# High and low parts for the second half's C product in an S5 and feed-forward block

## The diff under test

The second half's C product becomes three float32r matmuls for each float32 one. ScalarE rounds `c_gated` to `c_hi` in its steps 0 and 1, and the states to `z_hi` in its steps 4 and 5, behind waits for the states. GpSimd subtracts to get `c_lo` and `z_lo`, between its subtractions for w1. TensorE does all real parts first, when `z_lo[:, 0]` is there, then all imaginary ones, when `z_lo[:, 1]` is. Here `STATES_SECOND_AT` is 0, `W1_AHEAD` is 4, and `product` is the helper that the feed-forward uses, seen above.

```diff
--- before.py
+++ after.py
@@ -139,6 +139,8 @@
         c_nat, = overlaid(("c_nat", [P, KD, 2, STATES]))
         u2 = sb("u2", [P, KD, HTOK])
         c_gated = sb("c_gated", [P, 2, D])
+        c_hi, c_lo = sb("c_hi", [P, 2, D], F32R), sb("c_lo", [P, 2, D], F32R)
+        z_hi, z_lo = sb("z_hi", [P, 2, HTOK], F32R), sb("z_lo", [P, 2, HTOK], F32R)
         x = sb("x", [P, TILES, D])
         y = sb("y", [P, TILES, D])
         u_hi = sb("u_hi", [P, KD, TOK], F32R)
@@ -218,6 +220,7 @@
         pre_b_done, prefix_summed = sem("pre_b_done"), sem("prefix_summed")
         scanned, states_ready, minus_im_ready = sem("scanned"), sem("states_ready"), sem("minus_im_ready")
         c_done = sem("c_done")
+        c_hi_done, c_split, z_hi_done, z_split = (sem(n) for n in ("c_hi_done", "c_split", "z_hi_done", "z_split"))
         y_normed, y_turned, u2_copied, u2_hi_done, u2_late_hi_done, u2_lo_done = (
             sem(n) for n in ("y_normed", "y_turned", "u2_copied", "u2_hi_done", "u2_late_hi_done", "u2_lo_done"))
         w1_hi_done, w1_split, w2_hi_done, w2_split = (
@@ -514,6 +517,14 @@
                 split_w1(f)
             for f in range(W1_AHEAD, FT):
                 split_w1(f)
+                step = f - W1_AHEAD
+                if step < 2:
+                    pool.wait_ge(c_hi_done, step + 1)
+                    sub(c_lo[:, step], c_gated[:, step], c_hi[:, step].bitcast(F32)).then_inc(c_split, 1)
+                if step in (STATES_SECOND_AT + 4, STATES_SECOND_AT + 5):
+                    part = step - STATES_SECOND_AT - 4
+                    pool.wait_ge(z_hi_done, part + 1)
+                    sub(z_lo[:, part], z[:, 2 + part, half(1)], z_hi[:, part].bitcast(F32)).then_inc(z_split, 1)
 
             pool.wait_ge(ff_row_ready, 16)
             pool.wait_ge(b2_loaded, 16)
@@ -766,12 +777,15 @@
                     w1_low(step + 1)
                 w2_products(step - LAG)
                 if step == C_SECOND_AT:
-                    pe.wait_ge(states_ready, HALVES)
-                    for i in range(HTILES, TILES):
-                        c_product(i, 0)
-                    pe.wait_ge(minus_im_ready, HALVES)
-                    for i in range(HTILES, TILES):
-                        c_product(i, 1)
+                    pe.wait_ge(c_split, 2)
+                    for c in range(2):
+                        pe.wait_ge(z_split, c + 1)
+                        for i in range(HTILES, TILES):
+                            at = tile(i - HTILES)
+                            last = product(tile_bank(i)[:], z_hi[:, c, at], z_lo[:, c, at], c_hi[:, c], c_lo[:, c],
+                                           False, c == 1)
+                            if c == 1:
+                                last.then_inc(c_done, 1)
                 if step == TURN_SECOND_AT:
 
                     pe.wait_ge(rotated_in, HALVES)
@@ -940,6 +954,12 @@
                     split_w2(step + W2_AHEAD)
                 if step + W1_AHEAD < FT:
                     split_w1(step + W1_AHEAD)
+                if step < 2:
+                    copy(c_hi[:, step], c_gated[:, step]).then_inc(c_hi_done, 1)
+                if step in (STATES_SECOND_AT + 4, STATES_SECOND_AT + 5):
+                    part = step - STATES_SECOND_AT - 4
+                    act.wait_ge(states_ready if part == 0 else minus_im_ready, HALVES)
+                    copy(z_hi[:, part], z[:, 2 + part, half(1)]).then_inc(z_hi_done, 1)
                 if step == INPUT_SECOND_AT:
                     ff_input(1)
```

## What the kernel has to compute

```python
mod = t @ Wm + bm                                  # shift_a, scale_a, gate_a, shift_ff, scale_ff, gate_ff
u = _ln(y) * (1 + scale_a) + shift_a
xs = scan(exp(Lam * dt), u @ B_bar.T)              # complex
a_y = 2.0 * (xs @ Cc.T).real + D_diag * u
y = y + gate_a * a_y
y_norm = _ln(y) * (1 + scale_c) + shift_c          # t @ Wc + bc
h = gelu((y_norm * (1 + scale_ff) + shift_ff) @ W1 + b1)
return y + gate_ff * (h @ W2 + b2)
```

## Where the time went without the edit

| | before |
|---|---|
| time, median of 3 (lowest to highest) | 154.56 us (154.41 to 155.08) |
| the profiled execution's own time | 154.95 us |
| its span, slowest core (core 6) | 153.2 us |
| spans of the 8 cores | 150.6 to 153.2 us |
| TensorE busy (share of the span) | 143.7 us (94%) |
| VectorE / ScalarE / GpSimd busy | 93.4 / 70.6 / 41.6 us |
| TensorE's share of the chain that ended last | 87% |
| GELU (L932) / high part of h (L797), mean of one | 462 / 398 ns |
| low part of h (L968), mean of one | 441 ns |
| granted clock of TensorE, 68 to 76 us | 0.81 |
| the same, 84 to 92 us | 1.00 |

### Its profile

How to read it: one execution, slowest core, us unless ns; L and a number is a source line. 1 busy time by engine, 2 the same in 40 slices (tenths; PEclk the granted TensorE clock), 3 DMA queues, 4 the chain that set the end, 5 groups by cost and what they waited for, 6 DMA issues and landing times.

```text
span 153.2 us, 2321 instructions; the slowest of 8 cores (150.6 to 153.2 us)
## 1 busy us (share of the span) xinstructions
PE 143.7 (94%) x824; PEld 116.3 (76%) x824; DVE 93.4 (61%) x268; ACT 70.6 (46%) x154; POOL 41.6 (27%) x71
## 2 busy tenths in 40 slices
PE   0998799999999999999999999999999999999990
PEld 0995444688525798995789998888889989989960
DVE  0899994788786878999959937543221211352063
ACT  3196605976805595674145758443223233223210
POOL 2170874000240296335033333000000039200011
PEclk9999998888998888998888999999999999999997
DMA  5899999999999993297230000000000250011004
GB/s 94 244 307 310 354 343 335 340 284 303 331 349 338 336 288 91 43 282 295 47 90 0 4 0 0 0 0 4 0 0 1 12 56 4 0 71 68 0 0 137
DMA packets 6539, 22.07 MB, mean 144 GB/s; under 512 B 768, under 2 KB 2560, under 8 KB 4736
## 3 DMA queue, kind: packets, MB, share of 16 engines
q1 hardware_dynamic: 6384, 21.80, 46.7%
q10 hardware_dynamic: 144, 0.13, 0.3%
HBM read 20.87 MB, written 1.05 MB: 143 GB/s over the span
## 4 chain that ended last, share of the span: by engine, by line
PE 87%; DVE 8%; DMA 2%; issue 1%; ACT 1%; ACTq 0%
PE bank L718 10%; PE bank L727 10%; PE bank L719 10%; PE bank L534 10%; PE bank L535 10%; PE bank L536 9%; PE bank L560 5%; PE bank L676 5%; PE bank L550 5%; PE bank L604 3%; DVE x L968 2%; DMA small<-h_small 2%; DVE col L983 2%; DVE stats L1067 2%; PE bank L570 2%; PE bank L639 1%
## 5 line engine op out<-in xcount | busy, mean ns | idle before, releaser
L968 DVE TENSOR_TENSOR h_lo<-bank,h_hi 128x256 fp32r<-128x256 f32 (+1 forms) x29 | 12.8, 441 | 42.4 <-ACT h_hi L797 42.4
L438 POOL TENSOR_TENSOR w_lo<-w_raw,w_hi 128x512 fp32r<-128x512 f32 x16 | 21.4, 1345 | 45.1 <-ACT w_hi L797 36.2
L718 PE MATMUL bank<-u_hi,w_hi 128*128 128x256 f32 (+1 forms) x120 | 32.6, 301 | 0.3 <-ACT u_hi L803 0.3
L719 PE MATMUL bank<-u_hi,w_lo 128*128 128x256 f32 (+1 forms) x120 | 31.9, 295 | 0.0
L797 ACT ACTIVATE h_hi<-bank 128x256 fp32r<-128x256 f32 (+1 forms) x29 | 11.5, 398 | 30.4 <-PE bank L536 30.3
L718 PEld LDWEIGHTS bank<-u_hi,w_hi 128*128 128x128 f32 x120 | 23.6, 196 | 2.4 <-issue 1.0
L719 PEld LDWEIGHTS bank<-u_hi,w_lo 128*128 128x128 f32 x120 | 23.7, 197 | 1.5 <-issue 0.3
L534 PE MATMUL bank<-w_hi,h_hi 128*128 128x512 f32 x62 | 24.8, 400 | 0.0
L535 PE MATMUL bank<-w_lo,h_hi 128*128 128x512 f32 x62 | 24.8, 399 | 0.0
L536 PE MATMUL bank<-w_hi,h_lo 128*128 128x512 f32 x62 | 24.5, 395 | 0.0
L932 ACT ACTIVATE bank<-bank,small 128x256 f32<-128x256 f32 (+1 forms) x30 | 13.9, 462 | 23.1 <-PE bank L727 22.7
(11 more groups left out here) (171 smaller groups left out, 188.0 us busy)
## 6 DMA issues: line engine op xcount, KB each, us to landing
mod_w<-h_mod SPq DMA_DIRECT2D x7, 1024.0 KB, 19.7
w_raw<-h_w SPq DMA_DIRECT2D x7, 1024.0 KB, 19.6
prefix<-h_prefix SPq DMA_DIRECT2D x4, 256.0 KB, 4.9
x<-h_x SPq DMA_DIRECT2D x4, 256.0 KB, 10.8
w_raw<-h_w SPq DMA_DIRECT2D x2, 512.0 KB, 23.2
b_raw<-h_b SPq DMA_DIRECT2D x1, 512.0 KB, 10.0
c_nat<-h_c SPq DMA_DIRECT2D x1, 512.0 KB, 17.9
b_raw<-h_mod SPq DMA_DIRECT2D x1, 512.0 KB, 9.7
```

The lines of the kernel that those rows point to most:

```text
L438: return nc.gpsimd.tensor_tensor(o, a, b, ALU.subtract)
L718: nc.tensor.matmul(hidden(step), w1_hi[g][:, k, part], u_hi[:, k, tokens(step)], start=(j == 0), stop=False)
L719: nc.tensor.matmul(hidden(step), w1_lo[g][:, k, part], u_hi[:, k, tokens(step)], start=False, stop=False)
L968: return nc.vector.tensor_tensor(o, a, b, op)
```

## Measured

Change in run time: +2.5%.

The changed kernel takes 158.51 us (median of 10 runs, lowest 157.79) and the kernel before 154.76 us beside it. The ratio is 1.025, with a 95% interval of 1.0219 to 1.028: 2.5% slower, or 3.8 us. The profiled execution took 157.88 us, its slowest core (core 7) spans 156.1 us, and the other cores 154.0 to 156.0.

The account below looks back on a forecast made before the run. TensorE was taken to bound the kernel. The links in series put z's last low part at 74.8 us and the imaginary half's end at 76.4 for 74.48, 1.9 us later, with no later slack: 156.4 us, range 155.1 to 157.9.

Parts of the forecast that it names:

- the saving on TensorE alone: Second half's C product: twelve matmuls of 0.26 us take 3.1 us where it took 4.20, saving about 1.1 us.
- the length of the rest: C product, between real and imaginary half: TensorE idles about 2.9 us, from 71.9 until z's last low part at 74.8.
- ScalarE's wait, with the GELU held behind it: Step 4: ScalarE waits for the real states, done at 68.94 us, holding step 5's GELU that had begun at 65.84.
- the two low parts of c "push VectorE a little": Steps 0 and 1, where TensorE has work ahead: making c's low parts delays VectorE slightly; no size in us given.
- the rest may lift the granted clock, worth some tenths: TensorE's idling may raise the granted clock, 0.81 in 68 to 76 us before, gaining some tenths of a us.

## Looking back

### Why the direction was right and the size too small

**The main cause.** TensorE waits in the C product for the high and low parts of the second half's states. It rests 2.94 us between the real and the imaginary half, where it had no gap before. With the parts taken from the first half's states, which are ready long before, all work kept and only the wait gone, the kernel took 164.82 us beside 166.01 of the kernel before, 0.6% less, while the change as it is took 1.9% more than the kernel before on a chip with nearly the same times. Without the fall of the clock these two are 2.9 us apart from the first GELU to the last.

**Right: the saving on TensorE alone.** The forecast was 12 matmuls for 4.20 us, 1.1 us saved. Without waits the product took 3.15 us at the clock of 0.81, and the kernel gained 1.0 us by its ratio of 0.9942 (0.9907 to 0.9977).

**Right: the length of the rest.** The forecast added the links one behind another (real states, high copy, GELU, high and low part of h, w2's low part, imaginary states under GpSimd's subtraction, high copy, GpSimd's low part) and had TensorE idle for 2.9 us. It measured 2.94. Both ends came some 1.1 us later than forecast, counted from the first GELU (19.3 to 22.2 us on core 7, where the forecast's 71.9 and 74.8 us are 18.2 and 21.1 behind the first GELU at 53.70 of core 6); the length held because the delay of VectorE moved both.

**The reading behind it was too narrow.** The sum named ScalarE's wait, with the GELU held behind it, as the price. The links are real, but taking that one out doesn't take the loss away: with z's copies and subtractions a step later no GELU waited, the rests were 0.99 and 1.42 us, and the time between the first and last GELU was 102.77 us, no less than the 102.73 of the change as it is on a core without the half clock. With z's parts made on VectorE, no other engine between the states and their parts, TensorE still rested 2.02 us, while two VectorE operations lost about 1 us each beside GpSimd's subtractions. The states themselves come late. These are VectorE and TensorE on core 7 before the change:

```profile
59.12 1.86 DVE L968 TENSOR_TENSOR z<-z 128x256 f32<-128x256 f32 x2
...
70.41 0.43 DVE L968 TENSOR_TENSOR z<-z,part_s 128x256 f32<-128x256 f32 x1
...
69.04 4.37 PE L676 MATMUL bank<-c_gated,z 128*128 128x512 f32 x8
```

VectorE had the imaginary states at 70.84 us, and TensorE, in the product since 69.04 at 4.20 us for both halves, needed them at about 71.1: 0.3 us of slack, as an estimate from these rows. What the change put between, or ahead of them on VectorE, went onto TensorE beyond that, and the faster real half made the need earlier still. How much of the rest GpSimd's subtractions make through VectorE was not tested.

**Mis-sized: the two low parts of c "push VectorE a little".** On core 7 the real states ended 15.38 us behind the first GELU before the change and 16.24 after, 0.86 us later, as two VectorE operations took 2.94 us for 1.86 under c's low part and the w1 subtractions that it pushed back. The low part of h of step 4, which VectorE makes ahead of those states, began 2.0 us later (14.10 us behind the first GELU in place of 12.12), and TensorE waited 1.10 us for it ahead of w1 of step 6, a wait that the sum didn't have. With c's parts made ahead of the feed-forward, on a slower chip where this wait doesn't occur, the two operations took 1.86 us and 0.4 us was gained; that c's parts make the wait of 1.10 us is argued from the rows. VectorE operations with two operands in SBUF lose time there, and those with one in PSUM don't: the low part of h at 62.87 us took 0.41 us in the middle of GpSimd's subtractions (61.19 to 64.09 us). The Trainium skill, page "SBUF — State Buffer", section "SBUF: two separate sides", says that a VectorE operation with two inputs in SBUF and a GpSimd operation that reads SBUF take an exclusive lock, so that the later one waits for the whole of the other. By that rule the trace agrees (1.51 us in place of 0.41 under one subtraction of 1.27).

**Failed: "the rest may lift the granted clock, worth some tenths".** Behind the rest it fell, and the sum had no term for that. On five of eight cores the clock fell to 0.50 (1.2 GHz) behind the rest of 2.94 us, and it cost 1.5 us between two cores of one die (95.57 against 94.06 us from the first GELU to the last). The slowest core was one of them. With ten matmuls whose result nobody uses in the rest, no core fell, and the kernel took 1.0149 of the kernel before in place of 1.0191. The Trainium skill, page "TensorE: Matmul & The Clock Gate", section "What's actually happening", has the clock at 1.2 GHz for an idle TensorE until activity releases it; the trace agrees in the level. Some tenths did come back later: from the GELU of step 7 to that of step 9 core 7 took 5.64 us in place of 6.35, as it ran at 1.00 from 80 us on where the kernel before had 0.81 up to 80 us. On core 6, which didn't fall, the stretch at 0.81 from 68 to 80 us was gone as a whole and the change cost 2.20 us from the first to the last GELU (93.91 against 91.71), against 3.52 on core 7. The clock there was 1.00 already ahead of the rest, so the rest isn't shown to be what lifted it.

**The sum as it came out,** on core 7 up to the GELU of step 7, after less before: 1.10 us ahead of step 6, 2.94 us of rest, -0.2 us in the product (4.0 us for 4.20, as its second half ran at half clock), 0.6 us in w1 of step 7 at half clock. That is 4.4 us, and the measured shift is 26.87 - 22.43 = 4.44. Later 0.9 us came back, and 3.5 us remain at the last GELU; the kernel's medians differ by 3.8 us. The forecast had 1.9 us up to there and nothing behind it: 156.4 us, at most 157.9, against 158.51. What it lacked are the wait ahead of step 6 and the half clock, 2.5 us in all on this core.

### What to carry to other kernels

A split into high and low parts buys TensorE time, here 1.05 us (3.15 for 4.20), but puts two more operations between the producer and the matmul. Before adding them, read when the operand is ready and when TensorE comes to it; if the two lie a few tenths apart, as here 0.3 us, nearly the whole added chain becomes a rest of TensorE; of the three other placements tried here none left less than 1.75 us of it. Price a rest of TensorE in the middle of a dense stretch with the half clock behind it as well, and work given to GpSimd with the VectorE operations it holds up.

### What was not expected of the hardware

The fall to the half clock does not go with the rest alone, and it doesn't strike all cores: 5 of 8 after a rest of 2.94 us, 7 of 8 after each of 2.61, 2.23 and 2.02, 5 of 8 after 1.75, none after rests of 0.99 and 1.42 with the real half of the product between them, each counted in one profiled execution. It cost 1.2 to 1.5 us each time. So shortening the rest from 2.41 us in two parts to little more than 1.75 in one made the kernel no faster (1.0122 against 1.0112, on two chips), and filling one of 2.61 us with useless matmuls did (1.0149 against 1.0191). And of the four chips that ran the kernel before three were 7% slower, at a granted clock of 0.84 in place of 0.95; there the wait ahead of step 6 didn't occur, and the change cost 1.9% in place of 2.5%. It isn't the chip alone: in two executions of the kernel before on one of these chips, cores 2 and 3 were granted 0.99 to 1.00 and spanned 148.2 to 148.7 us, with 0.84 and 162.9 to 163.3 us on cores 0 and 1 of the same die.
